# Order of an output gating, the U products and GpSimd's query products between two rounds of a gated delta rule kernel

## The edit

On VectorE the gating of the last round's third output quarter, which stood between the two halves of U, stands in front of the first. On GpSimd the wait for the fold, which stood between the two pairs of query products, stands in front of both.

```diff
             def begin(R, last=None):
 
+                if last is not None:
+                    gated(last, 2)
                 dve.wait_ge(s["dec_pool"], R.at(0, 7, 7))
                 for i in range(2):
                     bank, _ = wait_full(dve, R, "kkq", i)
@@
                     dve.tensor_tensor(U[:, :, c4, :], DB[:, :, c4, :], src.unsqueeze(1).broadcast_to([P, RATIO, 4, C]), ALU.mult
                                       ).then_inc(s["u_c"], 1)
-                    if i == 0 and last is not None:
-                        gated(last, 2)
                 dve.wait_ge(s["u_c"], R.at(2, 0, 2))
                 small_blocks(R)
@@
                 norm(R, 3)
                 if R.nxt:
+                    pool.wait_ge(s["base"], R.following().at(1, 0, 23))
                     scale_q(R, 0)
-                    pool.wait_ge(s["base"], R.following().at(1, 0, 23))
                     scale_q(R, 1)
```

## What the kernel has to compute

```python
xn = layernorm(x)                                    # x: 4 x 512 x 256
q, k, v, z, b, a = split(xn @ W_qkvz, xn @ W_ba)     # 16 key heads, 32 value heads of 128
q, k, v = silu(causal_conv4(q, k, v))
beta, g = sigmoid(b), -exp(A_log) * softplus(a + dt_bias)
# per head, in chunks of 64 tokens; g is summed up inside a chunk
decay = where(tril, exp(g[:, None] - g[None, :]), 0)
M = where(stril, (k * beta) @ k.T * decay, 0)
T = inverse(I + M)                                   # U holds -M, the inversion starts from its 16x16 blocks
v_c, k_cumdecay = T @ (v * beta), T @ (k * beta * exp(g))
for each chunk:                                      # the recurrence
    v_new = v_c - k_cumdecay @ state
    out = (q * exp(g)) @ state + (q @ k.T * decay) @ v_new
    state = state * exp(g_last) + (k * exp(g_last - g)).T @ v_new
h = norm_w * rmsnorm(out) * silu(z)                  # the gating
s = h @ W_out
result = x + s * silu(ffn(xn))                       # the weights of ffn are looked up in a table of 16
```

## Where the time went without the edit

| | |
|---|---|
| time, median of 3 runs | 2268.04 us (2266.7 to 2269.03) |
| profiled execution: its time, its span | 2270.24 us, 2268.4 us |
| busy: TensorE, VectorE, ScalarE, GpSimd | 94%, 72%, 52%, 74% |
| mean granted TensorE clock | 0.973 |
| L501 query-key matmuls in the round shown below | 1039.41 to 1041.38 us |
| L1081 U (128x512) | 0.686 to 0.689 us each |
| L1280 gating of a quarter (128x512) | 0.743 us each |
| L1378 query product on GpSimd (128x512) | 1.277 us in the median |

### One profiled run, no edit

How to read it: one execution, slowest core, us unless ns; L and a number is a source line. 1 busy time by engine, 2 the same in 40 slices (tenths; PEclk the granted TensorE clock), 3 DMA queues, 4 the chain that set the end, 5 groups by cost and what they waited for, 6 DMA issues and landing times.

```text
span 2268.4 us, 75165 instructions
## 1 busy us (share of the span) xinstructions
PE 2126.9 (94%) x31952; PEld 1603.9 (71%) x31952; DVE 1624.3 (72%) x3083; ACT 1190.1 (52%) x2757; POOL 1671.5 (74%) x1774
## 2 busy tenths in 40 slices
PE   3799999999999999999999999999999999999998
PEld 2677777777777777777777777777777777776644
DVE  5777777777777777778777777777777777786322
ACT  2655555555555555655555555655555556554211
POOL 2778787878778778788877778888777887887200
PEclk8899999999999999999999999999999999999999
DMA  2211110111111101111111101111111101111100
GB/s 89 50 41 36 46 34 23 37 47 32 35 46 37 46 17 39 37 46 32 35 46 37 41 15 46 37 44 34 35 46 37 32 24 46 35 39 37 45 19 19
DMA packets 57485, 86.31 MB, mean 38 GB/s; under 512 B 7488, under 2 KB 30144, under 8 KB 57152
## 3 DMA queue, kind: packets, MB, share of 16 engines
q1 hardware_dynamic: 57152, 81.50, 14.4%
HBM read 76.92 MB, written 4.55 MB: 36 GB/s over the span
## 4 chain that ended last, share of the span: by engine, by line
PE 61%; DVE 23%; ACT 9%; issue 4%; POOL 2%; DMA 0%; DVEq 0%; POOLq 0%; SPq 0%; ACTq 0%
PE ps_p L676 9%; PE ps_two L452 8%; PE ps_two L425 5%; PE ps_state L425 5%; PE ps_p L613 4%; DVE terms L1121 3%; ACT qg L794 3%; PE ps_p L586 3%; PE ps_state L637 3%; PE ps_p L621 2%; DVE blocks L1092 2%; PE ps_p L452 2%; PE ps_p L734 2%; PE ps_p L487 2%; PE ps_p L482 2%
## 5 line engine op out<-in xcount | busy, mean ns | idle before, releaser
L1367 POOL TENSOR_TENSOR Sd<-St,el 128x512 f32<-128x512 f32 x192 | 201.3, 1048 | 239.0 <-DVEq L1261 239.0
L1406 POOL TENSOR_SCALAR Kg<-idx_s,lutb 128x134 f32<-128x134 int32 x480 | 355.9, 745 | 27.1
L1240 DVE TENSOR_SCALAR Vn<-ps_p,bR 128x128 f32<-128x128 f32 x512 | 168.3, 351 | 184.0 <-PE ps_p L586 108.3
L676 PE MATMUL ps_p<-w_o,hT 128*128 128x256 f32 x1000 | 278.1, 428 | 1.6 <-ACT V L830 1.6
L1019 DVE SCALAR_TENSOR_TENSOR cacc<-ps_state,cw,cacc 128x1022 f32<-128x1022 f32 (+2 forms) x192 | 244.2, 1272 | 8.7 <-ACT cacc L767 3.9
L1019 DVE SCALAR_TENSOR_TENSOR cacc<-ps_two,cw,cacc 128x1022 f32<-128x1022 f32 (+2 forms) x192 | 244.9, 1276 | 5.3 <-DVE cacc L1019 0.5
L425 PE MATMUL ps_state<-xnT,w_qkv 128*128 128x256 f32 x1024 | 234.8, 383 | 5.9 <-DVEq L1024 5.9
L425 PE MATMUL ps_two<-xnT,w_qkv 128*128 128x256 f32 x1024 | 236.2, 384 | 0.0
L676 PEld LDWEIGHTS ps_p<-w_o,hT 128*128 128x128 f32 x1000 | 206.9, 212 | 36.4 <-issue 2.8
L425 PEld LDWEIGHTS ps_state<-xnT,w_qkv 128*128 128x128 f32 x1024 | 194.1, 192 | 32.7 <-DVEq L1024 6.3
L425 PEld LDWEIGHTS ps_two<-xnT,w_qkv 128*128 128x128 f32 x1024 | 190.6, 191 | 24.9
(11 more groups left out here) (192 smaller groups left out, 5065.8 us busy)
## 6 DMA issues: line engine op xcount, KB each, us to landing
qg<-g_scratch SPq DMA_DIRECT2D x64, 512.0 KB, 6.1
g_st<-g_scratch SPq DMA_DIRECT2D x64, 256.0 KB, 8.4
w_qkv<-in_wqkvz SPq DMA_DIRECT2D x16, 512.0 KB, 3.9
w_z<-in_wqkvz SPq DMA_DIRECT2D x16, 256.0 KB, 3.2
w_o<-in_wout SPq DMA_DIRECT2D x16, 256.0 KB, 2.9
idx_s<-in_idx SPq DMA_DIRECT2D x32, 67.0 KB, 1.9
fw_scratch<-looked_up SPq DMA_DIRECT2D x32, 67.0 KB, 2.7
Kg<-in_x SPq DMA_DIRECT2D x2, 1024.0 KB, 5.7
```

The costliest lines, as they stand in the source:

```text
L676: m = pe.matmul(bank[:, b * D:(b + 1) * D], hT[:, t, a, 1 - b, :], w_o[:, a, :], start=(a == 0), stop=(a == RATIO - 1))
L1240: dve.tensor_scalar(Vn[:, cur, b], bank[:, 0:P], bR[:, R.par, b, c:c + 1], None, ALU.mult).then_inc(done, 1)
L1367: pool.tensor_tensor(Sd[:, :, :, :], St[:, c % 2, :, :, :], el[:, R.par, :, :, c].unsqueeze(3).broadcast_to([P, BB, RATIO, P]), ALU.mult). ...
L1406: m = pool.tensor_scalar(slots[k], idx_s[:, :], float(k), lutb[:, k:k + 1], ALU.is_equal, ALU.mult)
```

## Measured

Faster: a run takes 3.7% less time than it did.

The changed kernel takes 2182.3 us (median, 2181.6 to 2182.55) against 2267.4 us beside it: the ratio is 0.9625, 95% interval 0.9608 to 0.9642. The profiled execution has a span of 2180.7 us against 2268.4, and a mean granted TensorE clock of 0.992 against 0.973. That is 85 us less, where 41 were forecast.

What follows compares the result with a forecast made beforehand. TensorE, busy 94% of the span, was taken to set the pace, waiting once a round for VectorE's W. Savings of 1.4 us in 31 rounds, 43 us, less 2 us for uncovered GpSimd rounds, gave 2227 us, range 2208 to 2248.

Steps and rivals of the forecast that it cites:

- That TensorE waits for W once a round and a shorter chain comes off the time: TensorE ahead of the first block product: waits 1.9 us a round for VectorE's W; shortening U to W saves up to that.
- The gating in front of U fits into idle time and saves 0.6 us a round: VectorE: 0.75 us of gating fits into 1.97 us idle before the first U; the second U starts 0.6 us earlier.
- The fold, slow because of GpSimd, goes from 1.61 to 0.75 us: VectorE's blocks from U, slowed by contention with GpSimd's query products; with both pairs behind it, 0.8 us saved a round.
- The two together, 1.4 us a round and 43 us: VectorE's chain from U to W: gating's 0.6 us plus fold's 0.8 us a round, in 31 rounds.
- the 1.9 us of waiting can hold it: TensorE's wait ahead of the first block product is long enough for the whole 1.4 us a round to come off.
- If the fold gets no faster, the gating still brings its 19 us: Fallback case on VectorE: only the gating's saving remains, giving 2249 us.
- GpSimd's lost slack is just covered: GpSimd before the first decayed state: 2.7 us lost against 3.06 us idle; only 2 us taken off for uncovered rounds.
- The way to a slower kernel: GpSimd's slack smaller than read: recurrence waits about 1.7 us a round where 1.4 were won, 2278 us; slower 0.04.

## Afterwards

### Why the prediction was wrong: the chain was right, the clock behind the wait was left out

The main cause of the 85 us is that TensorE's stop ahead of the first block product became short, which counts twice: 46.5 us because VectorE's chain to W is 1.55 us shorter in each round, and 38 us because TensorE's clock no longer falls behind the stop. In the kernel before, the granted clock was at its lower level, 1.2 GHz, for 3.4 us in 24 of the 30 rounds after the first, and those rounds took 64.5 us instead of 62.9; in the changed kernel none of the 30 has such a fall. That the stop itself brings the falls was shown from both sides. Filling it in the old kernel with four matmuls whose results nobody reads made 2229.9 us of 2268.6, with the fold as slow as before and no fall in 30 rounds. Putting 0.85 us back into VectorE's chain of the changed kernel made 2231.5 us of 2182.3, with falls in 14 of 30 rounds.

- **That TensorE waits for W once a round and a shorter chain comes off the time: right.** The wait went from 1.9 to 1.0 us. It did not take the whole saving: the second U also releases, by way of ScalarE's copies, the banks that TensorE's transposes need, so TensorE itself comes to the stop 0.70 us earlier, and its 0.3 us stop for ScalarE's copy of the keys is gone.
- **The gating in front of U fits into idle time and saves 0.6 us a round: right where GpSimd's products moved as well.** From the start of the query-key matmuls to the start of the fold it is now 2.74 us instead of 3.44, 0.70 less. Two readings behind it were a little off. The turned output was not there before those matmuls began: the gating starts 0.1 us after them, released by it, and still fits. And the second U does not lag its bank by the first one's 0.45 us; it starts right behind the first.
- **The fold, slow because of GpSimd, goes from 1.61 to 0.75 us: right**, 0.751 in the median. With the query products alone moved behind the fold the kernel took 2204.85 us.
- **The two together, 1.4 us a round and 43 us: right in kind, a little small**; it was 1.55 us.
- **Failed step: the sum put 43 us of shorter chain against the stop ("the 1.9 us of waiting can hold it") and had no term for the clock, as if every microsecond of the stop cost one microsecond.** It took the clock as given. The mean before was 0.973, and the page listed the output matmuls at 428 ns where projections of the same shape took 384. Both pointed at stretches of 1.2 GHz somewhere in the round, which were not looked for. The missing term was worth 38 us; with it the time came to 2182.3 us, 26 us under the range.
- **If the fold gets no faster, the gating still brings its 19 us: wrong as well.** With the gating alone moved the kernel took 2259.5 us, 9 us less. The fold and a later step that both read SBUF twice wait for GpSimd's instruction in hand, so moving U 0.70 us forward changed which instructions met: 0.53 us won at the fold, 1.00 us lost at the step behind the first transpose.
- **GpSimd's lost slack is just covered: right.** It idled 0.65 us before the first decayed state instead of 3.06; 2.4 us went, 2.7 were forecast. The way to a slower kernel did not open.

What stays open: why a stop of 1.9 us brought a fall in 24 of 30 rounds of the old kernel and in 14 of 30 when it was put back into the new one, and why the 2.4 us stop of the kernel with only the gating moved brought no more than 22. Length alone does not settle it. The falls are regular, though: in that last kernel they come two or three rounds running and then miss one, each starting some 0.5 us later behind its stop than the one before, and with the stop put back they come in nearly every other round. What they keep step with was not tested. Stops of 1.0 us brought none in 60 rounds of two kernels; no kernel with a stop between 1.0 and 1.9 us was run.

### What to carry to other kernels

Where TensorE stops once a round, look at the granted clock of the few microseconds behind the stop and at the mean duration of the matmuls there; a bottleneck's stop may cost nearly twice its length, and then a shorter or a filled one is worth both. Read an instruction of VectorE with two SBUF inputs that is longer than its like beside GpSimd's timeline: if it ends at a fixed distance behind a GpSimd instruction, it waits for it, and what a shift brings depends on which instructions then meet. So two moves on engines whose instructions wait for each other should be priced together, and run apart as well: here they brought 9 and 64 us alone and 85 together.

### What the runs showed of the hardware

- A stop of TensorE of 1.9 us was followed, some 0.5 to 2 us after its end, by 3.4 us at 1.2 GHz in part of the rounds (24 of 30, and 14 of 30 in a second kernel), though TensorE was fully busy again by then; with stops of 1.0 us the clock stayed at 2.4 GHz in 30 of 30 rounds of each of two kernels, and so it did with the 1.9 us stop filled with matmuls. Such a fall cost 1.6 us.
- VectorE's fold (two inputs and the output in SBUF) took 0.75 us alone and up to 1.62 us when a GpSimd product was in hand; it then ended 0.55 us after that product. A 256-column step with two SBUF inputs and its output in PSUM took 0.50 and 1.50 us. U, with one input in PSUM and one in SBUF, took 0.69 us in all 64 cases of the kernel before, beside a query product too. The wait goes both ways: a query product took 1.73 us for 1.28 behind the fold.
